# Dividing an elementwise addition between GpSimd and VectorE by columns

## The diff under test

VectorE adds the last 256 of the 1024 columns, between its scans of k and the halves of v; GpSimd adds the first 768. Two consumers wait for both parts: ScalarE's exponential and the reload of r.

```diff
+        SP = 3 * T // 4
+        sp_ok = csem("s_dve_ok")
...
                     if n > 0 and n + 2 < NT:
                         wait(sp, s_ok, n)
+                        wait(sp, sp_ok, n)
                         sp.dma_start(rbuf[(n + 2) % 3], xT[n + 2, :, :]).then_inc(r_in[(n + 2) % 3], 16)
...
                         wait(act, s_ok, n + 1)
+                        wait(act, sp_ok, n + 1)
                         nc.scalar.activation(den[n % 2], den[n % 2], ACT.Exp, scale=-1.0).then_inc(y_ok, 1)
...
                         wait(dve, prek_ok, 2 * n + 2)
                         backward(gfk, d2, gfk_ok)
+                    if n > 0:
+                        wait(dve, l1_ok, n)
+                        wait(dve, l2_ok, n)
+                        dp = den[1 - p][:, SP:T]
+                        nc.vector.tensor_tensor(dp, dp, rbuf[(n - 1) % 3][:, SP:T], ALU.add).then_inc(sp_ok, 1)
+                    if n < NT:
                         wait(dve, ekv_ok, n + 1)
                         wait(dve, num_ok, n)
                         half(gfv, ekv, d, prev_ok, od, ev)
...
                         wait(pool, l1_ok, n + 1)
                         wait(pool, l2_ok, n + 1)
                         wait(pool, prek_ok, 2 * min(i, NT))
-                        nc.gpsimd.tensor_tensor(den[n % 2], den[n % 2], rbuf[n % 3], ALU.add).then_inc(s_ok, 1)
+                        d = den[n % 2][:, 0:SP]
+                        nc.gpsimd.tensor_tensor(d, d, rbuf[n % 3][:, 0:SP], ALU.add).then_inc(s_ok, 1)
```

## The computation

```python
ek = exp(minimum(k, 30.0));  ekv = ek * v          # k and v are the same input here
# forward and reverse scans along T:  a = a*decay + ekv ;  b = b*decay + ek
euk = exp(minimum(u + k, 30.0))
num = nf + nb - ekv + euk * v
den = df + db - ek + euk
out = sigmoid(r) * (num / maximum(den, 1e-08)) * (0.8 + 0.2 * tf)
```

## Baseline

| what | value |
|---|---|
| median of 3 runs | 1136.07 us (lowest 1135.71) |
| the profiled execution, its own time | 1135.37 us |
| its span in the trace | 1133.5 us |
| PE busy | 1045.8 us (92%) |
| DVE busy | 776.8 us (69%) |
| ACT busy | 592.5 us (52%) |
| POOL busy | 451.1 us (40%) |
| POOL line 358, the addition | 32 times, 2363 ns each, 36.0 us idle ahead of it in all, released by DVE line 294 |

### One profiled run, no edit

The page is one execution under the profiler, slowest core; times in us unless marked ns, Lnnn a source line. Parts: engine busy times, 40 slices in busy tenths (PEclk is TensorE's granted clock), DMA queues, the critical chain, the costliest instruction groups (busy, mean ns, idle before and its releaser), DMA issues. The chain is left out here.

```text
span 1133.5 us, 15697 instructions
## 1 busy us (share of the span) xinstructions
PE 1045.8 (92%) x5040; PEld 587.3 (52%) x5040; DVE 776.8 (69%) x1018; ACT 592.5 (52%) x972; POOL 451.1 (40%) x204
## 2 busy tenths in 40 slices
PE   2999999999999878989999999997889899999996
PEld 1344444444444422756666666664327466666663
DVE  5999999999999622556656655664224666666664
ACT  3778787888878610335555555555102433333332
POOL 6899999999999300001111111111000033333333
PEclk9999999999999999999999999998899999999998
DMA  3343334333343167844344354331669656868664
GB/s 134 130 144 125 141 130 149 131 139 139 130 149 112 65 252 297 319 135 131 112 148 153 111 175 143 112 111 56 250 257 341 192 186 222 292 231 290 233 222 148
DMA packets 83392, 196.54 MB, mean 173 GB/s; under 512 B 6802, under 2 KB 48914, under 8 KB 80276
## 3 DMA queue, kind: packets, MB, share of 16 engines
q1 hardware_dynamic: 83348, 195.97, 49.1%
HBM read 137.22 MB, written 58.73 MB: 173 GB/s over the span
## 5 line engine op out<-in xcount | busy, mean ns | idle before, releaser
L935 PE MATMUL bank<-work 128*128 (+1 forms) x1024 | 246.3, 384 | 7.1 <-PEq L513 4.2
L959 PE MATMUL bank<-work 128*128 (+1 forms) x512 | 232.0, 596 | 2.6 <-ACT work L1059 1.8
L373 PE MATMUL bank<-work,ident 128*128 128x512 f32 x384 | 191.1, 620 | 37.9 <-DVE work L302 37.1
L935 PEld LDWEIGHTS bank<-work 128*128 128x128 f32 x1024 | 188.3, 191 | 45.9 <-issue 25.4
L1104 POOL COPY xres<-work 128x1024 f32 (+1 forms) x32 | 33.4, 1043 | 368.9 <-DVE work L1041 368.9
L1114 POOL TENSOR_TENSOR work<-work 128x1024 f32<-128x1024 f32 x32 | 75.5, 2359 | 263.0 <-DVE work L1041 263.0
L959 PEld LDWEIGHTS bank<-work 128*128 128x128 f32 x512 | 97.7, 191 | 99.1 <-issue 92.9
L373 PEld LDWEIGHTS bank<-work,ident 128*128 128x128 f32 x384 | 65.7, 190 | 144.6 <-issue 100.9
L993 DVE TENSOR_TENSOR work<-bank,sbias 128x256 f32<-128x256 f32 x64 | 27.2, 424 | 145.7 <-PE bank L935 145.7
L294 DVE SCALAR_TENSOR_TENSOR work<-work,decay 128x512 f32<-128x512 f32 x128 | 121.9, 971 | 0.0
L373 PE MATMUL bank<-work 128*128 128x511 f32 x256 | 120.5, 593 | 0.0
(11 more groups left out here) (153 smaller groups left out, 1462.2 us busy)
## 6 DMA issues: line engine op xcount, KB each, us to landing
work<-in_kT SPq DMA_DIRECT2D x32, 512.0 KB, 3.3
work<-in_xT SPq DMA_DIRECT2D x32, 512.0 KB, 3.2
x0T_scratch<-work SPq DMA_DIRECT2D x32, 512.0 KB, 2.6
work<-x0T_scratch SPq DMA_DIRECT2D x32, 512.0 KB, 4.0
x1T_scratch<-work SPq DMA_DIRECT2D x32, 512.0 KB, 2.6
work<-x1T_scratch SPq DMA_DIRECT2D x32, 512.0 KB, 4.9
work<-in_x_nat SPq DMA_DIRECT2D x32, 512.0 KB, 4.5
out<-work SPq DMA_DIRECT2D x32, 512.0 KB, 3.0
```

The source lines that it names most:

```text
L373: return nc.tensor.matmul(ps[:, at:at + n], w, v, start=start, stop=not start, skip_group_check=True)
L935: last = nc.tensor.matmul(ps_s[p], xTb[p][:, c, :], Amat[:, i, :, c * 32:c * 32 + 32], start=(c == 0), stop=(c == NC - 1))
L959: last = nc.tensor.matmul(ps_o[:, cols], attT[:, k * P:(k + 1) * P], Bmat[k][:, i, cols], start=(k == 0), stop=(k == 1), skip_group_check= ...
```

## Measured

The edit cost 0.51% of the run time.

| what | before | after |
|---|---|---|
| median (10 runs each) | 1134.97 us | 1139.87 us |
| ratio after / before, 95% interval | | 1.0051 [1.0036, 1.0065] |
| span of the profiled execution | 1133.5 us | 1137.4 us |
| last store of stage 1 issued at | 392.2 us | 396.2 us |
| one tile in the steady part of stage 1 | 11.54 us | 11.68 us |

The change makes the kernel slower by half a per cent, and the interval leaves out 1. One of the ten runs of each kernel took far longer (2784.68 and 2204.97 us); the medians count it, the ratio leaves it out. All of the loss arises in stage 1: its last store goes out 4.0 us later and the span is 3.9 us longer. One tile is read from one line of VectorE's timeline to the same line of the next tile. This step is the same 29 times in a row, and 29 times 0.14 us are 4.1 us.

A forecast was written before the change was run, and what follows sets the result against it. The prediction took VectorE to bound stage 1: 0.4 us for the new operation less 0.18 for the addition's tail gives 0.2 us a tile, times 32 about 6 us, so 1142 us, range 1117 to 1152.

The forecast's parts named there:

- VectorE has no slack: Stage 1: VectorE is busy 92.32 of 92.32 us, so what lengthens its 11.54 us tile should lengthen the kernel.
- The price of the new operation: VectorE's added operation on 256 columns in stage 1: about 0.5 us, 0.4 net since neighbours overlap by 0.08.
- What comes back: At VectorE's halves of v, 0.18 us of the lost 0.95 goes with the addition's tail; the minimum's 0.8 stays.
- One reading: At VectorE's halves of v, the minimum was taken to start between the halves, costing 0.8 us.
- the minimum did not move out of the way: GpSimd's minimum cannot start before ScalarE's exponential ends at 206.71, so the 0.8 us stays, now on the first half.
- The strongest rival: At VectorE's halves of v, the whole 0.95 us is due to GpSimd's addition and vanishes: about 1118 us.
- the one by which nothing comes back: In stage 1, VectorE pays 32 times 0.4 us and regains none of the stall: 1149 us.

## Afterwards

### Why the prediction held, and the step that was mis-sized

**The main cause.** VectorE is the engine that sets the pace of stage 1: over 92.32 us it is busy 92.32, before and after. The change moves work to it from an engine with idle time. The new operation costs VectorE 0.32 us a tile net, the shorter addition of GpSimd gives back 0.18, and 0.14 us a tile is left: a tile goes from 11.54 to 11.68 us, the 29 steps between steady tiles make 4.1 us, and the kernel took 1139.87 us instead of 1134.97. Each part of the change was run alone: the shorter addition without VectorE's operation took 1130.53 us (11.35 us a tile), VectorE's operation without the shorter addition 1147.75 us (11.94), against 1134.49 for the kernel before in the runs beside them. Their sum, -0.19 and +0.40, is 0.07 over the 0.14 of the whole change: with the long addition its tail costs the new operation 0.26 us, 0.08 more than it cost the operation that stood there before, and in the whole change the two no longer meet.

**VectorE has no slack.** The prediction held that whatever lengthens VectorE's tile lengthens the kernel. Right: the new operation alone lengthened the tile by 0.40 us, more than its own net time, and nothing of it was filled in.

**The price of the new operation.** This is the term that was mis-sized. From 0.74 us for 512 columns and 1.21 for 1024 the prediction took 0.5 us for 256 columns, 0.4 net. It measured 0.39 us, 0.32 net. With 0.32 in the place of 0.4 the sum gives 0.14 us a tile, about 4.5 us for its 32 tiles, instead of the 6 that were forecast (its 0.22 us a tile was rounded to 0.2; unrounded it makes 7); the measured difference of medians is 4.9. The reference was a different instruction (a scalar-tensor-tensor operation), and a straight line through its two sizes was carried below both of them; which of the two made the error was not tried. The rest of the 2.1 us between 1142 and 1139.87 is the start: the forecast added to 1136.07, the median of three runs, where the median of ten is 1134.97.

**What comes back.** Behind the new operation VectorE runs the two halves of v, operations of 512 columns that took 0.92 and 1.52 us before the change where 0.74 is usual. The prediction split the 0.95 us lost there into 0.18 for the tail of GpSimd's addition and 0.8 for the start of its minimum on exp(-r), and held that only the first goes. Right: the halves went from 2.36 to 2.18 us together. The remaining 0.78 us vanishes when the minimum is left out (halves 1.41 us, tile 10.90, kernel 1118.25 us), so it was the minimum's, not the addition's. One reading was a little off: before the change the minimum starts not between the halves but 0.33 us into the first one (206.93 against 206.60), and it is the half behind that is stretched.

**Why the minimum did not move out of the way.** GpSimd was free earlier, but the minimum waits for ScalarE's exponential of the same tile; the trace shows 0.38 us of idle time ahead of it, ended by that exponential. It started 0.2 us after the start of VectorE's new operation, and the half behind that operation took 1.52 us, as predicted, in place of the second half. In every eighth tile, where ScalarE is later, it was the second half again.

**What the rival got wrong.** The strongest rival put the whole 0.95 us down to the addition, which would have made the changed kernel take about 1118 us. Then the shorter addition alone would have brought a tile to 10.6 us; it brought it to 11.35. The stated range, 1117 to 1152, took in this rival and the one by which nothing comes back (1149), so that the time fell into it says little; the runs of the parts decide between them.

The Trainium skill, page "SBUF — State Buffer", section "Who interferes with whom", says that a VectorE instruction with two SBUF inputs contends with a GpSimd instruction that reads SBUF, and not with one that only writes it. This case agrees: with the minimum replaced by a fill at the same place the halves take 1.41 us, with the minimum 2.18. The fill (0.95 us) is also shorter than the minimum (2.8), so these two runs do not part reading from length.

### What to carry to other kernels

Before you move work off an engine that has idle time onto the one that sets the pace, ask what the move can give back there: here 0.18 us of stall against 0.32 us of work. Where a few operations of the same shape take different times (0.74, 0.92 and 1.52 us for 512 columns), look for the instruction of the other engine that starts inside them or inside the operation ahead; that stall, 0.78 us a tile here, is worth more than the division of the addition, and it went when the GpSimd instruction was left out or replaced by a fill that reads nothing. Work put in front of such a stall did not fill it; the stall hit the operation behind.

### What the runs showed of the hardware

A VectorE operation that GpSimd's minimum stretches does not wait for the whole of it. In the steady part of stage 1 the stall from the minimum on exp(-r) was 0.78 us in every tile (1.52 us for a half against 0.74), though the minimum lasts 2.8 us, and it fell on the operation behind the one that was running when the minimum started. The minimum is held up too: the minimum on k, of the same shape, takes 2.77 us where VectorE is in a scan at its start; the one on exp(-r) takes 3.21 where 0.59 us of a half are left at its start (kernel before), 3.21 where 0.58 are left and 2.82 where 0.19 of the new operation are left (kernel after). So it seems to get in near the end of the operation that is running, and then keeps out the next. GpSimd's other minimum, on k, shows how long it keeps VectorE out; the timeline of the kernel before:

```profile
201.03 2.77 POOL L352 TENSOR_SCALAR work<-work 128x1024 f32<-128x1024 f32 x1
...
201.91 0.72 DVE L294 SCALAR_TENSOR_TENSOR work<-work,decay 128x512 f32<-128x512 f32 x1
```

VectorE's half starts 0.88 us into the minimum and is not stretched, nor is the operation on 1024 columns after it (1.21 us from 202.55), though the minimum runs until 203.80. In the kernel after, the half that stalls behind the new operation is let in at about 209.62 (208.84 and 0.78), 0.90 us after the minimum's start at 208.72. The Trainium skill, page "SBUF — State Buffer", section "SBUF: two separate sides", says that of a VectorE operation with two SBUF inputs and a GpSimd instruction that reads SBUF the one that starts first gets the shared ports for the whole instruction, and the other fully blocks; here the measurement decides, and only about the first 0.9 us of the minimum kept VectorE out. What GpSimd does in that part, and whether its length goes with the number of columns, stays open.

This holds for the minimum alone. GpSimd's addition of 1024 columns, which reads two inputs, still stalled a half that started 2.00 us after it (204.60 and 206.60 in the kernel before). Its tail cost that half 0.18 us, and the operation on 256 columns 0.26 us when that stood in its place; why it differs stays open.
